# Expert products: first products two batches ahead of second ones, longer rings, another release rule for the gathers

### What does this kernel compute?

```python
def _layernorm(x): ...                       # over the last axis, eps 1e-5

def graph_attention(feat, adj):              # 16 graphs of 512 nodes, 128 features
    h = feat @ W
    logits = (h @ a_1).T + h @ a_2 + (h @ a_12) @ h.T
    e = where(adj > 0, leaky_relu(logits, 0.2), -9e15)
    h_prime = softmax(e) @ feat
    return elu(feat @ W_1 + h_prime @ W_2)

def routed_experts(x):                       # 16 experts, 2 for each token, hidden width 256
    topk_vals, topk_idx = top_k(x @ gate_w + gate_b, 2)
    topk_w = softmax(topk_vals)
    h = relu(einsum('bsh,ehf->bsef', x, w1) + b1)
    expert_out = einsum('bsef,efh->bseh', h, w2) + b2
    y = x + sum(topk_w * expert_out[topk_idx])
    return layernorm(y) * gamma + beta

x = x + graph_attention(_layernorm(x), adj)
x = x + routed_experts(_layernorm(x))
```

### What was edited?

PE's second products lag two batches behind the first ones in place of one. The rings for that are made longer: tokens xg 28 to 32 tiles, w1 copies 12 to 14, rectified products hidT 8 to 12, and the stores of y stand 27 tiles behind in SP's order in place of 23. The buffers used in the set-up alone are given up early, which makes the room. A gather n waits for 18 + n/2 rectified pairs in place of 16 + 3n/5. On DVE the gate of graph 14, the rows of graph 15 and the copies of w1 for batch 3 come ahead of the loop over tiles, the copies of w1 are asked for one batch further ahead, and the slot and gate steps of the last graphs stand four tiles earlier in the loop.

```diff
--- before.py
+++ after.py
@@ -31,12 +31,13 @@
     META = 1
     ROW = D + META
     TU = 16
-    XS = 28
+    XS = 32
     YS = 16
     CH = 16
     BT = 4
-    WS = 12
+    WS = 14
     NB = 8
+    NH = 12
     GROUPS = ((0, 10), (10, G))
     FULL = [(g1 - g0) * N * K // P for g0, g1 in GROUPS]
     REAL = [f + E - 1 for f in FULL]
@@ -50,14 +51,14 @@
     BATCHES = -(-NT // BT)
     PER = 8
     SG = 3
-    SD = 23
+    SD = 27
     YB = 6
     AB = 2
     VB = 4
     RB = 4
     PARTS = 3
     LAST_PARTS = ((0, 2), (2, 4))
-    FIRST_PAIRS = 16
+    FIRST_PAIRS = 18
 
     bins = [nc.dram_tensor(f"expert_bins_{u}", (sum(PLACES[:u + 1]) * P, ROW), F32, kind="Internal").ap()
             for u in range(2)]
@@ -83,13 +84,8 @@
         tile_row = sb("tile_row", [P, XT // SQ + 2])
         ones = sb("ones", [P, P])
         half = sb("half", [P, 2 * TPG])
-        W_sb = sb("W_sb", [P, D])
-        a12_sb = sb("a12_sb", [P, D])
         a1_sb = sb("a1_sb", [P, 1])
         a2_sb = sb("a2_sb", [P, 1])
-        WT = sb("WT", [P, D])
-        a12T = sb("a12T", [P, D])
-        C_sb = sb("C_sb", [P, D])
         M_sb = sb("M_sb", [P, D])
         u1 = sb("u1", [P, 1])
         u2 = sb("u2", [P, 1])
@@ -97,6 +93,9 @@
         W21 = sb("W21", [P, 2 * D])
         gate_sb = sb("gate_sb", [P, E])
         gate_bias = sb("gate_bias", [P, E])
+        with ExitStack() as setup_only:
+            W_sb, a12_sb, WT, a12T, C_sb = (setup_only.enter_context(nc.sbuf_tensor(name, [P, D], F32))
+                                            for name in ("W_sb", "a12_sb", "WT", "a12T", "C_sb"))
         w2_sb = sb("w2_sb", [P, E * FC * D])
         b1_rows = sb("b1_rows", [E * FC, P])
         b1_cols = sb("b1_cols", [P, E * FC])
@@ -171,7 +170,7 @@
         xgT = sb("xgT", [P, NB, P])
         w1_cur = sb("w1_cur", [P, WS, F])
         w1_all = sb("w1_all", [P, E, F])
-        hidT = sb("hidT", [P, NB, F])
+        hidT = sb("hidT", [P, NH, F])
 
 
         final_mv = sb("final_mv", [P, VB, TPG, 2])
@@ -342,7 +341,7 @@
 
         def pairs_for_gather(g, n):
 
-            return min(FIRST_PAIRS + (g * TPG * K + n) * 3 // 5, NT // 2)
+            return min(FIRST_PAIRS + (g * TPG * K + n) // 2, NT // 2)
 
         def pairs_for_scatter(g, i, j):
 
@@ -789,11 +788,11 @@
 
             def hidden_relu(p):
                 act.wait_ge(s_mm1, p + 1)
-                wait_for(act, s_mm2, p // 2 - 1)
+                wait_for(act, s_mm2, p // 2 + 1 - NH // BT)
                 for t in (2 * p, 2 * p + 1):
                     e = experts.of(pos(t))
                     for c in range(FC):
-                        r = nc.scalar.activation(hidT[:, t % NB, c * P:(c + 1) * P], hidden_of(t, c), ACT.Relu,
+                        r = nc.scalar.activation(hidT[:, t % NH, c * P:(c + 1) * P], hidden_of(t, c), ACT.Relu,
                                                  bias=b1_cols[:, bass.ds(e * FC + c, 1)])
                 r.then_inc(s_hr, 1)
                 for t in (2 * p, 2 * p + 1):
@@ -1042,7 +1041,7 @@
                     pe.wait_ge(s_hr, t // 2 + 1)
                     mm(out_psum(t), ones_bf[0:PARTS * 32, :], b2_sum[:, bass.ds(e * D, D)], start=True, stop=False)
                     for c in range(FC):
-                        m2 = mm(out_psum(t), hidT[:, t % NB, c * P:(c + 1) * P],
+                        m2 = mm(out_psum(t), hidT[:, t % NH, c * P:(c + 1) * P],
                                 w2_sb[:, bass.ds((e * FC + c) * D, D)], start=False, stop=(c == FC - 1))
                 m2.then_inc(s_mm2, 1)
                 for t in batch(b):
@@ -1065,7 +1064,7 @@
             values(g, b, 3)
             tokens_transposes(2)
 
-            for step in range(1, BATCHES + 1):
+            for step in range(1, BATCHES + 2):
                 if step < BATCHES:
                     first(step)
                 if step == 2:
@@ -1076,7 +1075,8 @@
                     rows_transposes(g)
                 if step == 4:
                     ranks(g)
-                second(step - 1)
+                if step >= 2:
+                    second(step - 2)
                 if step == 1:
                     rows_transposes(g - 1)
                 if step == 2:
@@ -1460,21 +1460,21 @@
             elu_sum(g)
             rows(g - 1)
             stats(g, TPG, s_bn2, s_mv2)
+            gate(g - 1)
+            rows(g)
+            weights_copies(3)
             for t in range(NT):
                 b = t // BT
                 if t % BT == 0:
-                    weights_copies(b + 3)
+                    weights_copies(b + 4)
                 out_of(t)
-                if t == 3:
-                    gate(g - 1)
-                    rows(g)
-                if t == 5:
+                if t == 1:
                     slot(g - 1)
+                if t == 7:
+                    gate(g)
                 if t == 11:
-                    gate(g)
-                if t == 15:
                     slot(g)
-                if t == 17:
+                if t == 13:
                     tile_table(1)
                 if 18 <= t < 18 + 2 * G and t % 2:
                     add_beta((t - 18) // 2)
```

### What does the profiler show before the change?

The page is one execution under the profiler, slowest core; times in us unless marked ns, Lnnn a source line. Parts: engine busy times, 40 slices in busy tenths (PEclk is TensorE's granted clock), DMA queues, the critical chain, the costliest instruction groups (busy, mean ns, idle before and its releaser), DMA issues.

```text
span 485.3 us, 11583 instructions
## 1 busy us (share of the span) xinstructions
PE 421.0 (87%) x3193; PEld 364.3 (75%) x3215; DVE 390.3 (80%) x1805; ACT 319.4 (66%) x860; POOL 331.2 (68%) x336
## 2 busy tenths in 40 slices
PE   6799999999989999989979899999999999992000
PEld 6477777787767877858778799999999999992000
DVE  5546799999899999998788777688979879796556
ACT  3788988888978889877756476656566566460000
POOL 2412158887768877767675768777877777777773
PEclk9999999999999999999999899999999999997555
DMA  8636865754654546339101465657777786655222
GB/s 247 215 122 196 257 229 155 256 194 142 228 205 111 191 143 228 126 76 295 45 30 34 126 154 148 174 142 195 193 186 184 199 208 182 175 138 151 70 76 70
DMA packets 82275, 78.84 MB, mean 162 GB/s; under 512 B 7795, under 2 KB 67619, under 8 KB 80934
## 3 DMA queue, kind: packets, MB, share of 16 engines
q1 hardware_dynamic: 73446, 60.99, 42.6%
q0 software_dynamic: 8192, 16.86, 12.2%
q10 hardware_dynamic: 576, 0.26, 0.2%
HBM read 44.44 MB, written 33.65 MB: 161 GB/s over the span
## 4 chain that ended last, share of the span: by engine, by line
PE 38%; DVE 38%; issue 10%; POOL 8%; ACT 3%; DVEq 1%; DMA 1%; ACTq 0%; POOLq 0%
PE bank L1045 14%; PE bank L1030 13%; POOL yy L647 8%; DVE bn L1106 5%; DVE prob L1122 4%; DVE no_edge L1100 3%; PE bank L1017 3%; DVE row_out L1164 2%; DVE x_sb L1147 2%; DVE z L1135 2%; DVE mv L1111 2%; DVE top_no L1276 2%; DVE x_sb L1143 2%; PE bank L1043 2%; DVE top L1271 1%
## 5 line engine op out<-in xcount | busy, mean ns | idle before, releaser
L591 POOL DMA_INDIRECT expert_bins<-row_out,slots x128 | 136.6, 1068 | 53.3 <-issue 25.8
L647 POOL DMA_INDIRECT yy<-expert_results,slots x128 | 137.9, 1077 | 39.1 <-issue 34.2
L796 ACT ACTIVATE hidT<-bank,b_cols 128x128 f32<-128x128 f32 x316 | 86.8, 383 | 53.1 <-PE bank L1030 46.2
L1045 PE MATMUL bank<-w_sb,hidT 128*128 x632 | 93.7, 291 | 0.0
L1045 PEld LDWEIGHTS bank<-w_sb,hidT 128*128 128x128 f32 x632 | 84.5, 194 | 2.0
L1030 PE MATMUL bank<-xgT,w_cur 128*128 128x128 f32 x632 | 77.6, 276 | 0.0
L897 PEld LDWEIGHTS bank<-vh,probT 128*128 128x128 f32 x512 | 63.3, 192 | 15.5 <-issue 13.9
L1030 PEld LDWEIGHTS bank<-xgT,w_cur 128*128 128x128 f32 x632 | 73.8, 192 | 0.3
L889 PE MATMUL bank<-featT,qT 128*128 128x512 f32 x128 | 65.3, 592 | 1.7 <-issue 0.5
L897 PE MATMUL bank<-vh,probT 128*128 128x128 f32 x512 | 65.5, 276 | 1.1 <-ACT probT L679 1.1
L1393 DVE SCALAR_TENSOR_TENSOR y<-bank,xg 128x128 f32<-128x128 f32 x158 | 47.2, 344 | 23.7 <-PE bank L1045 22.8
(11 more groups left out here) (153 smaller groups left out, 755.7 us busy)
## 6 DMA issues: line engine op xcount, KB each, us to landing
adj_sb<-in_adj_dram SPq DMA_DIRECT2D x16, 1024.0 KB
expert_bins<-xg SPq DMA_DIRECT2D x10, 1032.0 KB, 8.9
expert_results<-y SPq DMA_DIRECT2D x78, 128.0 KB
xg<-expert_bins SPq DMA_DIRECT2D x38, 258.0 KB, 4.3
x_sb<-in_x_dram SPq DMA_DIRECT2D x16, 256.0 KB
out_dram<-x_sb SPq DMA_DIRECT2D x15, 256.0 KB
expert_bins<-row_out,slots POOLq DMA_INDIRECT x128
w_all<-in_L_ffn_w_dram SPq DMA_DIRECT2D x1, 2048.0 KB, 14.3
```

What stands on the lines that cost most here:

```text
L591: nc.gpsimd.indirect_dma_start(bins[u], bass.IndirectOffsetOnAxis(ap=slots[:, g, i, j:j + 1], axis=0), row_out[:, r, j, i, :], None).then_ ...
L647: nc.gpsimd.indirect_dma_start(yy[:, b, i, j * D:(j + 1) * D], None, results[0:rows, :], bass.IndirectOffsetOnAxis(ap=slots[:, g, i, j:j + 1],
L796: r = nc.scalar.activation(hidT[:, t % NB, c * P:(c + 1) * P], hidden_of(t, c), ACT.Relu, bias=b1_cols[:, bass.ds(e * FC + c, 1)])
L1045: m2 = mm(out_psum(t), hidT[:, t % NB, c * P:(c + 1) * P], w2_sb[:, bass.ds((e * FC + c) * D, D)], start=False, stop=(c == FC - 1))
```

### How fast was the old version?

| what | us |
|---|---|
| median of three runs (lowest to highest) | 488.99 (487.75 to 490.97) |
| profiled execution, its own time | 487.08 |
| its span in the profile | 485.3 |
| PE busy | 421.0 (87%) |
| DVE busy | 390.3 (80%) |
| ACT busy | 319.4 (66%) |
| POOL busy | 331.2 (68%) |
| the 128 gathers of L647 on POOL | 137.9, mean 1077 ns |

### Did it help?

New time over old: 1.008, so slower.

| | before | after |
|---|---|---|
| median us (lowest to highest), 18 runs each | 487.94 (485.89 to 490.97) | 491.77 (488.77 to 495.53) |
| profiled execution, its own time | 487.08 | 493.03 |
| its span | 485.3 | 491.3 |
| first gather starts | 301.52 | 306.98 |
| span behind the first gather's start | 183.8 | 184.3 |

The ratio of after to before is 1.008, 95% interval 1.0057 to 1.0103: slower by 3.8 us.

What follows compares the result with a forecast made beforehand. The prediction took POOL's gapless stream of gathers as the bound, so only its start could move: 489.0 us plus 0.9 us for later scatters made 489.9. It predicted 489.8 us, range 486.0 to 494.0.

Steps and rivals of the forecast that it cites:

- the end is set by POOL's stream of gathers: Expert stage: 128 gathers, 301.52 to 478.16, 176.6 us, then 7.1 us of tail; PE's last work lies some 40 us earlier.
- the new rule on pairs frees nothing: POOL's gathers: idle never over 0.3 us for rectified pairs, so loosening the wait for pairs gains nothing.
- the rate of the gathers stays: POOL's gathers in the expert stage: still 1.38 us each, 1.08 us of work and 0.30 us between two.
- the scatters end 0.9 us later: DVE: graph 14's slots stand behind one more group of w1 copies, 0.89 us, which puts +0.9 us on POOL's scatters.
- the arrival of tile 22: DVE's y for the first gather: later by 1.8 us and 0.9 us, at about 297, leaving 4 to 5 us for its store.
- the strongest way to slower: PE stalls for batch 3's w1 copies, graph 15's slots slip 4.5 us: 494.5 us; chance 0.12 for slower by over 1%.
- the lag of two removes no PE idle time in the full stretch: PE in the expert stage: same work, and two batches of lead remove no idle time where it is already full.

### Why was the prediction right on the bound and short on the size?

The main cause: the second products now run two batches behind the first ones, y of tile 22 is made 8.6 us later (302.51 in place of 293.92), POOL's first gather waits for it (5.41 us idle, start at 306.98 in place of 301.52), and the 128 gathers behind it run without a gap to the end. With the order of the work alone put back, and the longer rings and the new rule on pairs kept, the kernel took 487.2 us against 488.5 for the kernel before; the changed kernel takes 491.8 against 487.9.

- That the end is set by POOL's stream of gathers, and not by PE, held. The span behind the first gather's start is 181.1 to 184.7 us in all eight executions profiled, while the start moves from 301.5 to 308.9. PE's last work moved from 439.6 to 452.7 us, still over 38 us ahead of the end. With the first gather alone held back in the kernel before, it waited 4.63 us and the time rose by 6.3 us (3.1 to 7.0 by the interval of the ratio).
- That the new rule on pairs frees nothing held as far as waits show it: no gather waited over 0.3 us for rectified pairs, before or after. The rule stayed in the kernel with the order put back, which lost nothing; that kernel was 0.3% faster than the one before, and whether the rule, the rings or the stores have a part in that is open.
- That the rate of the gathers stays held: 177.2 us for 128 after, 176.6 before.
- That the scatters end 0.9 us later, by one more group of w1 copies ahead of graph 14's slots, misread DVE's order, and that it came near is luck. Two groups, for batches 3 and 4, stand ahead of those slots in both kernels, with four y tiles fewer after, and so do the rows of graph 15. Graph 14's slots came 3.8 us later (276.55 in place of 272.76), graph 15's slots and first scatter 2.4 us later (290.66 in place of 288.30 for the scatter), and the last scatter ended at 301.56 in place of 301.22 only because the eight of them took 10.9 us in place of 12.9. None of it had weight, as the first gather waited for y.
- The step that failed is the arrival of tile 22. The prediction had it "later by one batch of first products, 1.8 us, and by the 0.9 us, so at about 297", with 4 to 5 us left for its store; it therefore left the first gather where the scatters put it, and came to +0.9 us. The measured shift is 8.6 us, and y to gather took 4.5 us, so all of the slack of 3.1 us was used and 5.5 us were left over in the profiled pair. Forecast were +0.9 us, measured are +3.8. That 491.8 lies inside the range of 486 to 494 owes something to luck: the sum started from 489.0, the median of three runs, and eighteen gave 487.9.
- Two things make the 8.6 us. First, 5.2 us are a whole step, the time from the first products of batch 6 to those of batch 7, behind which the second products of tile 22 now stand. The prediction counted PE as a queue that is always full, in which one batch of second products fewer ahead of a batch of first products brings the latter forward. At the start of the stage that doesn't happen. With the second products of batch 0 and the w1 copies of batch 3 both put back early, the first products of batch 6 ran at 288.39, as before (288.14) and no earlier: PE waited 1.86 us for the ranks of graph 14, ran the next first products in 3.76 us at half clock, and waited twice more. Tiles 22 and 23 still came at 299.33, and that kernel was 2.0 us slower than the one before (0.8 to 3.4).
- Second, 3.4 us are later first products. PE lost the work that had filled its wait for the rows of graph 14, sat idle 2.59 us and ran at a granted clock of 0.62 from 264 to 273. A stall of PE that costs clock was named as the strongest way to slower, but in the wrong place (w1 copies of batch 3) and by the wrong path: graph 15's slots did slip, by 2.4 us and not by a batch, and the scatters made it up, so that the loss came in by y of tile 22. Moving the w1 copies alone left +3.6 us and moving the second products of batch 0 alone +3.1 us, neither to be told from the whole +3.8; both together left +2.0, and the intervals of all four overlap. A part of the 3.4 us may belong to the profiled execution and not to the change: the first products of batch 0, ahead of any reordered work, took 3.46 us in place of 2.03. It is a small one: with the w1 copies alone moved, the first products of batch 1 were only 0.4 us late and those of batch 6 still 3.1, and with the lag of two from step 7 on the same slow start (3.48 us) left those of batch 6 only 0.4 us late.
- That the lag of two removes no PE idle time in the full stretch held. It even adds some: ACT, now one batch further ahead of DVE, waits in its program order for the variances of finished graphs, 80.6 us in 15 waits in place of 49.4 in 9, and PE then waits 4.5 us for ACT's copies of the transposed tokens (xgT). With the lag of two only from step 7 on, the kernel took 488.0 us against 488.5 for the kernel before and 487.2 for the one with the order put back: it brings nothing, and 0.8 us of cost stand between the last two in the medians.

These rows of the waits after (of the list from 240 us on) show the last point:

```profile
ACT final_root L803 <- DVE final_var L1414: 80.6, 15, 10.6
...
PE bank L1029 <- ACT xgT L786: 4.5, 5, 1.3
```

What stays open: how the +3.8 us split between the whole step and the idle stretch. In the traces of the profiled pair it is 5.2 and 3.4 us of the lateness of tile 22, but the times of the kernels with one or both repairs are too close to each other to price either, and none of them is free of the half clock. The lag on PE and the order on DVE that goes with it were only put back together, so the runs tell the order of the work from the rings and rules, and not these two from each other; that the whole step comes from the lag is read from PE's rows. Open is also what makes the kernel with the order put back 0.3% faster than the one before.

### What carries over to other kernels?

When a gapless stream on one engine sets the end, look for the last thing that its first item waits for, and count that item's slack against each step of the reorder; a deeper pipeline can put its first output back by a whole step, 5.2 us here, where the front is paced by waits, since the work that was put off then doesn't bring the rest forward. Work that looks delayable may be what fills a wait: taking it out showed here as idle time, and then as half clock. A lag can be switched on behind the critical first items, where it cost 0.8 us in the medians against the same kernel with a lag of one; here it had nothing to bring either, as a busy PE was not the bound.

### What did the runs show of the hardware?

- TensorE's granted clock fell behind short idle stretches in this case: after 2.59 us without a matmul the next 9 us had 0.62 of full speed, and the sixteen first products took 2.76 us, or up to 3.75 us in another kernel, in place of 1.95. The Trainium skill (TensorE: Matmul & The Clock Gate, "What's actually happening") names two levels, 1.2 and 2.4 GHz; 3.75 against 1.95 us agrees with that. Whether and where it falls varies by execution. The first products of batch 0 took 2.03 us in four of the eight profiles and over 3.1 in the other four, with the same order of work ahead of them. And after the same idle stretch of 1.94 us ahead of the rows of graph 15, the clock from 274 on was 0.66 for 5 us in the kernel before, and 1.00 in the one with the lag of two from step 7 on.
- A gather on POOL that overlaps a copy of w1 from SBUF to SBUF on DVE is longer in the mean. In the profile after, the 35 gathers that overlap such a copy take 1.32 us and the 93 others 0.99; before it is 1.30 (36) and 0.99 (92). It isn't all: 8 of the others after took over 1.2 us as well, beside sums and the like on DVE, and 14 of the 35 took less than 1.2. One of the long ones, on DVE and on POOL:

```profile
308.09 0.89 DVE L1362 COPY w_cur<-w_all 128x256 f32 x4
```

```profile
308.27 1.54 POOL L646 DMA_INDIRECT yy<-expert_results,slots  x1 [0.30 <-ACT hidT L795]
310.11 0.94 POOL L646 DMA_INDIRECT yy<-expert_results,slots  x1 [0.30 <-issue]
```

The Trainium skill (SBUF — State Buffer, "SBUF: two separate sides") says that DVE and GpSimd share one pair of SBUF ports as an exclusive lock, and that a float32 copy within SBUF on DVE keeps GpSimd from writing descriptors. The rows agree in kind; no run here took the copies away, so neither the cause nor its price is shown. As an estimate from the means, 35 times 0.33 us are 11 us of the stream that sets the end, and less if a longer gather is simply more likely to overlap a copy.
